# Attention convolution on one core: group order, split moves, GpSimd order, and who subtracts the mean

**Profile.** How to read it: one execution, slowest core, us unless ns; L and a number is a source line. 1 busy time by engine, 2 the same in 40 slices (tenths; PEclk the granted TensorE clock), 3 DMA queues, 4 the chain that set the end, 5 groups by cost and what they waited for, 6 DMA issues and landing times.

```text
span 4910.4 us, 154696 instructions
## 1 busy us (share of the span) xinstructions
PE 4148.9 (84%) x59924; PEld 3627.1 (74%) x59924; DVE 2996.4 (61%) x5456; ACT 1951.9 (40%) x3849; POOL 3408.3 (69%) x2322
## 2 busy tenths in 40 slices
PE   0002999999999999999999999999999999999998
PEld 0002888888887888888888888788888888888887
DVE  8997555555555655555555556555655555656554
ACT  0001444444444444444444444444444444444443
POOL 0002777777777777777777777777777777777775
PEclk9999999999999999999999999999999999999999
DMA  9784888887787888888888888888887788888885
GB/s 373 312 366 163 232 233 237 238 236 232 233 233 231 235 234 232 241 231 236 237 236 240 233 240 237 231 232 233 240 240 232 237 237 239 235 233 241 234 236 171
DMA packets 1000864, 1180.74 MB, mean 240 GB/s; under 512 B 416580, under 2 KB 863944, under 8 KB 995784
## 3 DMA queue, kind: packets, MB, share of 16 engines
q1 hardware_dynamic: 715400, 607.59, 41.2%
q0 software_dynamic: 110656, 402.70, 24.1%
q10 hardware_dynamic: 174080, 160.50, 13.8%
HBM read 627.02 MB, written 220.18 MB: 173 GB/s over the span
## 4 chain that ended last, share of the span: by engine, by line
POOL 41%; DMA 31%; issue 18%; DVE 4%; PE 3%; POOLq 1%; ACTq 1%; ACT 1%; DVEq 0%; SPq 0%
DMA out_y<-res 27%; POOL yl L388 11%; POOL xraw L378 10%; POOL xl L383 7%; POOL slab L399 6%; DMA agvg<-in_x 4%; POOL sums L402 4%; POOL res L414 2%; PE psv L485 1%; DVE slab L683 1%; DVE res L683 1%; ACTq L251 1%; PE psp L538 1%; POOLq L227 1%; POOL slab L394 1%
## 5 line engine op out<-in xcount | busy, mean ns | idle before, releaser
L485 PE MATMUL psv<-wvh,xl 128*128 128x256 f32 (+1 forms) x3072 | 1071.9, 349 | 130.3 <-ACT vtok L618 130.3
L528 PE MATMUL psc<-agvg 126*32 126x78 f32 x40960 | 1108.4, 252 | 29.4 <-issue 6.9
L528 PEld LDWEIGHTS psc<-agvg 126*32 126x32 f32 x40960 | 986.9, 112 | 182.7 <-issue 100.3
L485 PE MATMUL psv<-wvl,xh 128*128 128x256 f32 (+1 forms) x3072 | 1043.0, 340 | 0.0
L485 PE MATMUL psv<-wvh,xh 128*128 128x256 f32 (+1 forms) x3072 | 1040.0, 339 | 0.0
L646 ACT ACTIVATE yh<-y 128x1024 fp32r<-128x1024 f32 x256 | 273.1, 1067 | 1427.1 <-issue 1198.3
L767 DVE TENSOR_TENSOR y<-psc,y 128x156 f32<-128x156 f32 x1016 | 298.6, 294 | 797.3 <-PE psc L528 786.9
L485 PEld LDWEIGHTS psv<-wvh,xl 128*128 128x128 f32 x3072 | 580.5, 189 | 231.1 <-ACT vtok L618 182.8
L538 PE MATMUL psp<-wph,yl 128*128 128x256 f32 x2052 | 628.6, 306 | 142.2 <-POOL yl L388 136.2
L622 ACT ACTIVATE vtok<-psv,vscale 128x256 f32<-128x256 f32 x768 | 364.4, 474 | 912.9 <-PE psv L485 906.8
L414 POOL DMA_DIRECT2D res<-in_x x254 | 183.6, 723 | 750.4 <-DMA out_y<-res 720.2
(11 more groups left out here) (81 smaller groups left out, 7143.9 us busy)
## 6 DMA issues: line engine op xcount, KB each, us to landing
agvg<-in_x SPq DMA_DIRECT2D x32, 4096.0 KB, 12.1
slab<-in_x POOLq DMA_DIRECT2D x256, 512.0 KB, 6.1
xraw<-in_x SPq DMA_DIRECT2D x512, 256.0 KB, 4.4
res<-in_x POOLq DMA_DIRECT2D x254, 512.0 KB
out_y<-res POOLq DMA_DIRECT2D x254, 512.0 KB, 5.4
agvg<-vtok ACTq DMA_DIRECT2D x1024, 126.0 KB
agvg<-vtok SPq DMA_DIRECT2D x1024, 126.0 KB
scr_probs<-tl SPq DMA_DIRECT2D x256, 324.0 KB
```

Of the source, the lines that this page charges most:

```text
L485: last = nc.tensor.matmul(psv[:, bank, at * C:(at + n) * C], x_part[:, k, 2 * a + row, first:first + P], w_part[:, a, ki, kj].rearrange("p ...
L528: last = nc.tensor.matmul(psc[part, s % 2, n // 4, 3 * GR * (g - g0):3 * GR * (g - g0 + 1)], vg[0:KP, k, g, n * HD:(n + 1) * HD], probs[:, n],
```

**Timings so far.**

| item | value |
| --- | --- |
| median of 3 runs | 4922.3 us |
| profiled execution | 4911.98 us, span 4910.4 us |
| TensorE matmul busy | 4148.9 us (84%) |
| TensorE weight load busy | 3627.1 us (74%) |
| GpSimd busy | 3408.3 us (69%) |
| VectorE busy | 2996.4 us (61%) |
| ScalarE busy | 1951.9 us (40%) |
| DMA, mean rate | 240 GB/s |
| granted TensorE clock | 0.996 |
| chain that ended last | GpSimd 41%, DMA 31%, issue 18%, VectorE 4%, TensorE 3% |
| x less mean on GpSimd, 128x1024 | 1982 ns, 256 times |
| logits plus bias on VectorE, 128x648 | 829 ns mean over the kernel's middle |

**Computes.**

```python
m, s = mean(g), var(g)                      # per image and group of 8 channels
z = (g - m) / sqrt(s + eps)                 # GroupNorm, 32 groups
pooled = 2x2 mean of z
a = softmax((pooled @ attn_w.T + attn_b) * scale)     # 8 heads, 9 x 9 per window
v = einsum('blpi,poi->blpo', unfold3x3_stride2(z), Wp) # nine 256x256 products per window
o = einsum('bnlpq,bnlqd->bnlpd', a, v)
y = fold3x3_stride2(o) @ proj_w.T + proj_b
return x + y
```

**Modification.**

- v's five groups of products are reordered: the group with one output (256 columns) comes first, the one with two outputs second. The count of evictions that the third group waits for becomes 1 in place of 2.
- ScalarE's five moves of v are issued as three at the old place and two after the exponential.
- On GpSimd, the pooling sum and its load go from before `y_lo` to the end of the step.
- `less_mean` goes from GpSimd to VectorE, between the last `y_out` and `res_add`.

```diff
-EV = (2, 3, 5, 7, 9)
+EV = (1, 3, 5, 7, 9)
...
-            def less_mean(t):
-                k = ring(t, 2)
-                wait(pool, s_xl[k], pairs(t, 32, 32))
-                cols = xraw[:, k].rearrange("p a r (g c) -> p (a r) g c", c=GC)
-                mean = gmean[:, image(t)].unsqueeze(1).unsqueeze(3).broadcast_to([P, 4, GROUPS, GC])
-                nc.gpsimd.tensor_tensor(cols, cols, mean, ALU.subtract).then_inc(s_xm, 1)
...
                 if present(t + 3):
                     x_lo(t + 3)
-                if present(t + 4):
-                    less_mean(t + 4)
-                if present(t + 5):
-                    sum_slab(t + 5)
-                if present(t + 6):
-                    load_slab(t + 6)
                 if present(t + -1):
                     wait(pool, s_ra, lin(t, 2))
                 if present(t):
...
                     store_res(t + -1)
                 if present(t):
                     bias_res(t)
+                if present(t + 5):
+                    sum_slab(t + 5)
+                if present(t + 6):
+                    load_slab(t + 6)
...
                 if i == 0:
+                    last = product(t, bank, 0, 0, 2, 1)
+                elif i == 1:
                     product(t, bank, 0, 0, 0, 1)
                     last = product(t, bank, 1, 0, 1, 1)
-                elif i == 1:
-                    last = product(t, bank, 0, 0, 2, 1)
...
-                    for n in range(2 - i):
-                        ki = 2 * i + n
+                    for n in range(1 + i):
+                        ki = 2 - 2 * i + n
...
-                    move_v(act, t + 1, NG // 2, NG)
+                    move_v(act, t + 1, NG // 2, NG // 2 + 3)
...
                 if present(t + 3):
                     exp(t + 3)
+                if present(t + 1):
+                    move_v(act, t + 1, NG // 2 + 3, NG)
                 if ahead:
                     v_out(t + 2, 2)
...
+            def less_mean(t):
+                k = ring(t, 2)
+                wait(dve, s_xl[k], pairs(t, 32, 32))
+                cols = xraw[:, k].rearrange("p a r (g c) -> p (a r) g c", c=GC)
+                mean = gmean[:, image(t)].unsqueeze(1).unsqueeze(3).broadcast_to([P, 4, GROUPS, GC])
+                nc.vector.tensor_tensor(cols, cols, mean, ALU.subtract).then_inc(s_xm, 1)
...
                     y_out(t, 3)
+                if present(t + 4):
+                    less_mean(t + 4)
                 if behind:
                     res_add(t + -1, 1)
```

**Forecast.** TensorE was to become the bound at about 16.1 us a step; 0.3 us charged for late moves made 16.4 against 17.1. 256 times 0.7 us is 180 us, so 4922 - 180 = 4742 us, range 4655 to 4870.

**After the run.** Change in run time: -0.66%.

The changed kernel takes 4885.18 us (median of 12 runs, 4862.27 to 4911.94); the kernel before took 4918.32 us in the same comparison (12 runs). The ratio is 0.9934, with a 95% interval of 0.9914 to 0.9953, so it is about 33 us faster. The forecast was 4742 us, 4655 to 4870.

What follows compares the result with a forecast made beforehand.

Steps and rivals of the forecast that it cites:

- the price of the late moves: Two of ScalarE's moves, now between the exponential and the third group's evictions and just before the combination: 0.3 us a step.
- the estimate of 16.1 us a step: The step expected with TensorE as the bound, before 0.3 us was charged for ScalarE's two late moves.
- the 2.4 us to spare before the fifth group: Slack between the third group's evictions and the fifth group's need of the bank; two moves would eat 2.0 to 2.6 us.
- the gap that it read as 3.2 us: GpSimd's pooling sums and slab load, about 3.2 us to be taken out of the path to yl.
- GpSimd and the output store: A loop said to set the 17.1 us step: GpSimd's work delays yl, the store follows, its landing starts the next list.
- The two standstills of TensorE: Weight loads waiting for yl (0.84 us a step) and v's first evictions (0.67), estimated at about 1.0 us real standstill together.
- VectorE's subtraction: The mean's subtraction moved to VectorE: about 1.3 us, mostly within the 1.03 us in which it waited for the projection.
- The forecast danger: The two late moves delay the fifth group and next combination over 1 us beyond the gain: 17.3 us step, about 4970 us.
- The strongest way to slower: Late moves make the fifth group and next combination wait, about 4970 us; slower by any way had chance 0.10.
- The other half of that sentence: The fifth group's wait, which with the next combination's wait was to exceed the gain by more than 1 us.

**Why the prediction was wrong.**

**The main cause.** The change gained 33 us and not the 180 forecast because two of ScalarE's five moves of v were put behind the exponential. With that one part undone the kernel took 4733.9 us, ratio 0.9634 to the kernel before, against 0.9934 with it: about 3% of the time, some 150 us. The moves land 3 to 5 us after their issue, TensorE waits for them at the start of the combination (75.6 us in the run), and in this kernel it also stands 205 us without its next instructions. With the moves kept late but awaited only before the bank that reads them, the waits for them were gone, those for instructions fell to 52 us, and the kernel took 4753.1 us (ratio 0.9673). So the harm comes with the wait at the combination's start, and not with the transfers by themselves.

**The step that failed** is the price of the late moves. The prediction said that they "also land just before the combination that reads them" and charged 0.3 us a step for that and for the delayed evictions together. The measured net is 0.030 x 4918 / 256 = 0.58 us a step, and that is what is left after a gain: undoing the split brings back 148 us (0.58 us a step) of waits for ScalarE's evictions, which the estimate of 16.1 us a step had silently counted as free. No kernel measured reached that step, 4666 us by the same sum; the best took 4733.9 us. The gross price was 281 us of new waits, 1.1 us a step, nearly four times what was charged: 0.30 us of waits for the moves and 0.80 us of waits for instructions, which had no term in the sum at all. More went through the clock, 0.982 against 0.993 with the split undone. The reading to be done was a landing time: the prediction took the moves' issue time (1.3 us each) and had no row for how long one takes to land among the other transfers. Nor had it one for the 2.4 us to spare before the fifth group, and the gap that it read as 3.2 us is 3.45 us; neither moved the outcome.

**What was right.** GpSimd and the output store did set the step: GpSimd held 41% of the chain and the store 27%, and after the change GpSimd holds none. The two standstills of TensorE put at about 1.0 us a step were 266 us of matmul waits, 1.04 us a step, and 13 us are left. TensorE did become the bound. VectorE's subtraction was put at 1.3 us and takes 1.21. The forecast total of 4742 us, a gain of 3.7%, is nearly that of the kernel without the split (3.7%). That agreement is partly luck: there the 0.6 us a step lost is a wait for ScalarE's evictions, behind five moves in a row, and not the cost that I had in mind.

**The forecast danger was the right one but too cheap.** The strongest way to slower named the late moves making the next combination wait; a range that ended at 4870 us gave it too little weight. The other half of that sentence, evictions of v held up behind the two moves, cost only 5.8 us in all in the changed kernel. But it was hidden there and not absent: with the wait for the moves put off to the bank that reads them, so that TensorE came sooner, the same evictions cost 137.2 us.

**What the other parts are worth.** With the group order and the subtraction alone (slab work and moves as before) the kernel took 4793.5 us, ratio 0.9757. Adding the later slab work brought it to 4733.9 us. With the slab work early and the moves late it took 5054.6 us. So the parts do not add: the slab order is worth 60 us without the split and some 170 us with it. The group order and VectorE's subtraction were not taken apart.

**What stays open.** That the issue waits are waits for instruction blocks is shown by the trace; why the block comes late is not. It does come later: in the 3 us ahead of the combinations 75 packets of the instruction queue begin in the kernel before, 66 with the moves undivided and 80 with the late moves awaited later, but only 15 in the changed kernel. Nor is it shown how the wait for the moves brings this about: of the changed kernel's 104 combinations that began with such a wait 46 had a stop, of the 152 that began without one 59 had. Traffic alone does not explain it: averaged over 28 combinations the combinations' second microsecond had a DMA share of 0.25 before and 0.74 after, but the kernel that awaits the late moves later has 0.88 there and few stops. Another reading is that a pause of TensorE ahead of the combination lets the load get through, since every kernel with few stops has over 130 us of such pauses (for yl or v's evictions) and every kernel with many has little over 20 at most. The steps speak against it: with the moves undivided 59 steps had no such pause in the 9 us ahead of the combination, and none of these had a stop of over 0.5 us, and with the moves awaited later stops were not rarer behind a pause (21% of 127) than without (6% of 123). Whether the split can be had for nothing, with SyncE's DMAs also thinned out, was not tried.

**What to carry to other kernels.**

When a DMA is moved closer to its reader, price it by its landing time under the traffic of that stretch, not by its issue time: here moves of 126 KB needed 3 to 5 us, and issuing them 1.8 us earlier, beside a 512 KB store, gained nothing that could be measured (4871.5 us). Give a late transfer its own semaphore and wait for it where it is read; that alone took the ratio from 0.9934 to 0.9673. And test a bundle of changes part by part: one of four parts ate four fifths of what the rest had gained.

**What the runs showed that I had not expected.**

- TensorE's instruction supply can become a limit in a stretch of many short matmuls: stops of up to 4.1 us inside the combination, 205 us in all, while the same instructions cost 6.9 us of such waits before.
- A stop of 2.98 us halves TensorE's clock: granted 1.00 before it, 0.50 (1.2 in place of 2.4 GHz) from 2 us into it on, back at 1.00 only some 6 us after it, although the engine was busy again from 2264 us on.
- A stop of this kind can be told in a trace: it ends 2.2 to 3.5 us after a packet of the instruction queue has begun, and from one stop to the next TensorE runs a whole number of blocks of 256 instructions.
- VectorE and GpSimd slow each other. The subtraction of two SBUF operands on VectorE took 1214 ns beside an idle GpSimd and 2870 ns when GpSimd's two sums ran at the same time, and the second sum took 1600 ns in place of 738 (the first was not slowed, 1293 and 1299 ns). The page of the Trainium skill "GPSIMD Engine Reference", section "Specifications", says that the SBUF interfaces are shared and that VectorE instructions with two SBUF inputs contend; this trace agrees. So the later place of the pooling sums did two things: it took them off GpSimd's path, and it kept them clear of the subtraction. What each is worth was not measured. The rows behind this, from 2000 to 3000 us: first the kernel after, then the one with slab work and moves put back.

```profile
L728 DVE TENSOR_TENSOR xraw<-xraw,gmean 128x1024 f32<-128x1024 f32 x58 | 70.4, 1214 | 0.0
L395 POOL TENSOR_TENSOR sums<-slab 128x256 f32<-128x256 f32 x59 | 43.5, 738 | 5.2
```

```profile
L726 DVE TENSOR_TENSOR xraw<-xraw,gmean 128x1024 f32<-128x1024 f32 x60 | 172.2, 2870 | 0.0
L395 POOL TENSOR_TENSOR sums<-slab 128x256 f32<-128x256 f32 x60 | 96.0, 1600 | 5.5 <-POOL slab L392 0.4
```
